# Reordering the opening, the routing and the padding of a convolution and mixture-of-experts kernel

**Trace summary.** The page is one execution under the profiler, slowest core; times in us unless marked ns, Lnnn a source line. Parts: engine busy times, 40 slices in busy tenths (PEclk is TensorE's granted clock), DMA queues, the critical chain, the costliest instruction groups (busy, mean ns, idle before and its releaser), DMA issues.

```text
span 232.3 us, 4516 instructions
## 1 busy us (share of the span) xinstructions
PE 199.5 (86%) x1186; PEld 165.4 (71%) x1186; DVE 128.1 (55%) x468; ACT 113.1 (49%) x251; POOL 125.9 (54%) x143
## 2 busy tenths in 40 slices
PE   7699989699999839797299999999999999999700
PEld 7466878589988637575288888888888888888500
DVE  5252687764787976667235555555555555555400
ACT  2477655335554113543145565655566565556200
POOL 6403025981776468066556665654257777666630
PEclk9999999859999985999979999999999999999955
DMA  6999300110111054017863444644132555521100
GB/s 190 383 389 375 100 1 13 35 38 12 45 33 46 25 142 108 15 35 222 202 181 112 126 120 106 169 135 144 48 100 73 160 151 154 154 78 44 45 24 0
DMA packets 22263, 26.34 MB, mean 113 GB/s; under 512 B 4176, under 2 KB 16980, under 8 KB 22240
## 3 DMA queue, kind: packets, MB, share of 16 engines
q1 hardware_dynamic: 17888, 17.46, 26.4%
q0 software_dynamic: 4064, 8.60, 10.9%
q10 hardware_dynamic: 288, 0.01, 0.1%
HBM read 15.84 MB, written 11.41 MB: 117 GB/s over the span
## 4 chain that ended last, share of the span: by engine, by line
PE 69%; DVE 10%; POOL 4%; issue 4%; SPq 3%; ACT 3%; DMA 1%; POOLq 1%; DVEq 0%
PE ps_y L443 13%; PE ps_gu L341 11%; PE ps_gu L417 10%; PE ps_gu L425 7%; PE ps_gu L422 7%; PE ps_h L433 7%; PE ps_z L405 4%; PE ps_y L307 3%; POOL out L1049 2%; PE ps_gu L321 1%; DMA zt<-zsa 1%; SPq L291 1%; DVE bn L683 1%; SPq L289 1%; PE ps_gu L357 1%
## 5 line engine op out<-in xcount | busy, mean ns | idle before, releaser
L1036 POOL DMA_INDIRECT zsb<-zt x38 | 37.0, 974 | 28.8 <-DMA zsb<-zt 13.2
L585 ACT ACTIVATE sg<-ps_gu,zt 128x256 f32<-128x256 f32 x76 | 36.1, 475 | 26.1 <-PE ps_gu L425 22.0
L1027 POOL DMA_INDIRECT zsa<-zr x32 | 31.9, 996 | 27.2 <-DVE zr L785 9.2
L341 PE MATMUL ps_gu<-pad,ckw 128*128 128x256 f32 x192 | 45.8, 394 | 0.0
L1049 POOL DMA_INDIRECT out<-zt x38 | 36.9, 972 | 16.0 <-issue 9.5
L443 PEld LDWEIGHTS ps_y<-wall,hT 128*128 128x128 f32 x304 | 39.5, 191 | 6.6 <-issue 3.4
L896 DVE TENSOR_TENSOR hh<-ps_gu,sg 128x512 f32<-128x512 f32 x38 | 26.3, 691 | 31.8 <-ACT sg L585 31.8
L443 PE MATMUL ps_y<-wall,hT 128*128 x304 | 40.3, 275 | 2.3 <-DVE zr L776 1.5
L341 PEld LDWEIGHTS ps_gu<-pad,ckw 128*128 128x128 f32 x192 | 37.1, 197 | 6.8 <-issue 1.4
L417 PE MATMUL ps_gu<-wall,z_lo 128*128 x76 | 38.1, 502 | 3.3 <-DVE z_lo L888 2.4
L904 DVE SCALAR_TENSOR_TENSOR zt<-ps_y,zt 128x128 f32<-128x128 f32 x76 | 23.1, 346 | 21.9 <-PE ps_y L443 21.9
(11 more groups left out here) (157 smaller groups left out, 214.9 us busy)
## 6 DMA issues: line engine op xcount, KB each, us to landing
zt<-zsb SPq DMA_DIRECT2D x38, 131.0 KB
zt<-zsa SPq DMA_DIRECT2D x38, 67.0 KB
xt<-x_rows SPq DMA_DIRECT2D x8, 256.0 KB, 7.4
ew<-gate_up_w SPq DMA_DIRECT2D x8, 256.0 KB, 6.7
xp<-x_pairs SPq DMA_DIRECT2D x8, 256.0 KB, 8.0
zsb<-nulls SPq DMA_DIRECT2D x8, 131.0 KB, 4.2
wall<-down_w SPq DMA_DIRECT2D x1, 1024.0 KB, 11.7
ckw<-conv_k SPq DMA_DIRECT2D x1, 768.0 KB, 6.0
```

What stands on the lines that cost most here:

```text
L341: last = nc.tensor.matmul(dst, ckw[:, h * BANDS + k, :], pad[n % 2][:, h * IMG:(h + 1) * IMG, below:below + PAIRS, dx:dx + WW], start=k == ...
L585: nc.scalar.activation(sg[u % 2][:, s, :], ps_gu[u % 2][:, s * N:s * N + H], ACT.Silu, scale=zt[:, u % RING, s, RSTD:RSTD + 1]).then_inc(s ...
L1027: nc.gpsimd.indirect_dma_start(zsa, bass.IndirectOffsetOnAxis(zr[:, i, SLOT_A:SLOT_A + 1].bitcast(U32), 0), zr[:, i, :], None, bounds_chec ...
L1036: nc.gpsimd.indirect_dma_start(zsb, bass.IndirectOffsetOnAxis(row[:, SLOT_B:SLOT_B + 1].bitcast(U32), 0), row, None, bounds_check=last_row ...
```

**Starting point.**

| what | value |
|---|---|
| time of the profiled execution, its span | 234.28 us, 232.3 us |
| busy: PE, VectorE, ScalarE, GpSimd | 86%, 55%, 49%, 54% |
| PE busy in 40:50, 80:90, 110:120 us | 7.71, 5.92, 5.55 of 10 us (granted clock 0.71, 0.76, 0.83) |
| PE busy in each 10 us from 120 to 210 us | 10.00 (granted clock 1.00) |
| VectorE busy in 30:40, 40:50 | 7.69, 8.00 of 10 us |
| first convolution matmul, first gate matmul of the experts | 14.52 us, 86.94 us |
| end of list A paddings' issue, seven paddings of list B (L291) | 107.36 us, 3.54 us from 107.55 us |
| last base written (L768), region bounds cast (L833) | 97.93 us, 102.54 us |
| values of the second table read by SyncE (L259) | 0.80 us from 111.33 us |

**Reference program.**

```python
x = x + relu(conv3x3(layernorm_c(x, 1e-6), kernel, groups=8) + bias)   # 16 images of 16x16, 128 channels
flat = x.reshape(-1, 128)                                              # 4096 tokens
t = layernorm_t(flat, 1e-5)
logits = t @ router_w.T                                                # 8 experts
topk_vals, topk_idx = top_k(logits, 2); topk_w = softmax(topk_vals)
g, u = t @ w_gate[e], t @ w_up[e]                                      # 128 -> 256 each
y = (silu(g) * u) @ w_down[e]                                          # 256 -> 128
out = flat + sum over the token's two experts of topk_w * y
```

**Modification.** The three products of a gate tile now run high by high, high by low, low by high, and the wait for the low part stands before the last. On VectorE the residual of a chunk's second half is taken before the previous chunk's ordering, and for the last chunk before its top two; statistics of x move ahead of the residual; the region bounds are cast inside the slots of the last chunk; the second table is computed one unit sooner; the low part of unit 0 comes ahead of the slots. SyncE issues the paddings of list B behind the first four units of the second round. In the opening, loads are reordered (convolution weights ahead of gate weights), chunk 0 is normalised before router and weights are evicted, and only two experts' weights are centred before the first convolution.

```diff
             load_x(0)
             load_x(1)
+            sp.dma_start(ckw[:], conv_k).then_inc(ck_loaded, 16)
             load_gate_up(0)
             load_gate_up(1)
-            sp.dma_start(ckw[:], conv_k).then_inc(ck_loaded, 16)
             load_xp(0)
+            load_x(2)
             load_gate_up(2)
-            load_x(2)
             load_gate_up(3)
+            load_x(3)
             load_gate_up(4)
+            load_gate_up(5)
             load_xp(1)
-            load_gate_up(5)
-            load_x(3)
...
-            for e in range(1, E):
-                sp.dma_start(zsb[bass.ds(ends_at[E + e], P), :], nulls[:]).then_inc(b_padded, 16)
...
-            load_set(U1, U2, zsa, ROW_A, tab2, 2 * TILES)
+            load_set(U1, U1 + 4, zsa, ROW_A, tab2, 2 * TILES)
+            for e in range(1, E):
+                sp.dma_start(zsb[bass.ds(ends_at[E + e], P), :], nulls[:]).then_inc(b_padded, 16)
+            load_set(U1 + 4, U2, zsa, ROW_A, tab2, 2 * TILES + 8)
...
                     pe.wait_ge(z_hi_ready, u + 1)
-                    pe.wait_ge(z_lo_ready, u + 1)
...
-                nc.tensor.matmul(dst, z_lo[u % 2][:, s, :], hi, start=True, stop=False)
+                nc.tensor.matmul(dst, z_hi[u % 2][:, s, :], hi, start=True, stop=False)
...
-                nc.tensor.matmul(dst, z_hi[u % 2][:, s, :], hi, start=False, stop=False)
+                nc.tensor.matmul(dst, z_hi[u % 2][:, s, :], lo, start=False, stop=False)
...
-                nc.tensor.matmul(dst, z_hi[u % 2][:, s, :], lo, start=False, stop=True).then_inc(gu_ready, 1)
+                if s == 0:
+                    pe.wait_ge(z_lo_ready, u + 1)
+                nc.tensor.matmul(dst, z_lo[u % 2][:, s, :], hi, start=False, stop=True).then_inc(gu_ready, 1)
...
             transpose_x(0)
-            for e in range(1, 4):
-                centre(e)
+            centre(1)
...
                 if n == 0:
-                    centre(4)
-                    centre(5)
+                    centre(2)
+                    centre(3)
...
                 if n == 0:
-                    centre(6)
-                    centre(7)
+                    for e in range(4, E):
+                        centre(e)
...
-            router_blocks()
-            weight_heads(0)
             normalise_x(0)
             act.wait_ge(pads_zeroed, 2)
             pad_both(0)
+            router_blocks()
             normalise_x(1)
-            for e in range(1, 4):
-                weight_heads(e)
+            weight_heads(0)
             act.wait_ge(bias_loaded, 16)
             add_bias(0)
+            weight_heads(1)
             for n in range(CHUNKS):
+                if n >= 2:
+                    weigh(n - 2)
                 if n + 1 < CHUNKS:
                     pad_both(n + 1)
-                if n >= 2:
-                    weigh(n - 2)
+                if n == 0:
+                    weight_heads(2)
+                    weight_heads(3)
...
+                if b == LAST:
+                    dve.wait_ge(base_ready, LAST + 1)
+                    nc.vector.tensor_copy(base_i[:], base[0:1, LAST, :]).then_inc(regions_ready, 1)
...
-                nc.vector.tensor_copy(base_i[:], base[0:1, LAST, :]).then_inc(regions_ready, 1)
...
-            weight_tails(0)
             shift_x(1)
             dve.wait_ge(pads_zeroed, 2)
             pad_odd_of_first()
-            for e in range(1, 4):
-                weight_tails(e)
+            weight_tails(0)
             stats_x(2)
+            weight_tails(1)
             stats_x(3)
...
             for n in range(CHUNKS):
-                if n >= 1:
-                    residual(n - 1, 1)
-                if n == 0:
-                    shift_x(2)
+                if n == 1:
+                    residual(0, 1)
                 if n == 2:
                     shift_x(3)
-                if n == 4:
+                if n == 3:
                     shift_x(4)
+                if 1 <= n <= 2:
+                    stats_x(2 * n + 2)
+                    stats_x(2 * n + 3)
+                    variance_x(n + 2)
                 if n == CHUNKS - 1:
                     early_table()
                 residual(n, 0)
+                if n == 0:
+                    shift_x(2)
+                    for e in range(2, E):
+                        weight_tails(e)
...
                     variance_t(n - 1)
+                    if n == CHUNKS - 1:
+                        residual(n, 1)
                     top_two(n - 1)
-                    if n == CHUNKS - 1:
+                    if n < CHUNKS - 1:
                         residual(n, 1)
                     order_pair(n - 1)
                     scale_gap(n - 1)
-                if n == 0:
-                    for e in range(4, E):
-                        weight_tails(e)
-                if 1 <= n <= 2:
-                    stats_x(2 * n + 2)
-                    stats_x(2 * n + 3)
-                    variance_x(n + 2)
+            z_tails(0)
             slots(LAST - 1)
...
             write_weights(LAST - 1)
-            z_tails(0)
             top_two(LAST)
...
                 if u == 2:
                     slots(LAST)
                     write_weights(LAST)
+                    full_counts()
                 if u == 3:
-                    full_counts()
-                if u == 4:
                     full_table()
...
+            rstd_x(3)
             half_rstd_t(0)
-            rstd_x(3)
+            rstd_x(4)
             for n in range(CHUNKS - 1):
                 dispatch(n, 0, TT // 2)
                 half_rstd_t(n + 1)
                 dispatch(n, TT // 2, TT)
-                if n == 0:
-                    rstd_x(4)
```

**Effect.** The changed kernel takes 214.01 us (median of 4 runs, 213.63 to 214.38); the kernel before took 234.25 us beside it. The ratios leave out slow executions, those over 1.5% above the fastest of the same kernel in the same rounds, while the medians given here include them, so a ratio isn't the quotient of two of these medians.

What follows compares the result with a forecast made beforehand. TensorE was taken to bound the kernel, with gains only in its waits before 120 us: 1.5 + 4.5 + 2.6 + 2.1 + 0.8 = 11.5 us, so 222 us, range 217.5 to 228.

Steps and rivals of the forecast that it cites:

- The step that failed: TensorE from 120 us on: no idle time, so reordering three products of equal shape shortens none of them there.
- The forecast's other sentence: Everything behind the second round's start: shifted, not changed.
- Convolution chunks: Two residual waits, about 3.4 us, go, plus 2.0 us of low clock; 4.5 of these 5.4 us taken.
- Opening: TensorE's 2.2 us wait for the first normalised rows: 1.5 us gained, since convolution weights load ahead of the first gate weight.
- Handover: Handover to the experts: about 0.9 us from the third residual wait and 1.7 from the low part, together 2.6 us.
- Between the rounds: TensorE's 4.5 us wait for a load: load issued at about 110.2, gaining 2.1 us, perhaps 0.8 of low clock.
- The way to the other side: Residual ahead of ordering delays VectorE, rank matmuls and scatters, low clock spreads: 234 us; slower by over 2% had chance 0.02.

**Why the prediction was wrong.**

The direction was right, the size was little more than half of what came (11.5 us forecast, 20.2 measured). The time came from three sources of like size: waits that had held TensorE in the convolution chunks, with the low clock behind one of them (6.9 us of the spans' difference), the stall between the two rounds of list A with its low clock (5.0 us), and the expert units, whose pitch fell from 3.13 to 2.95 us (5.0 us over 30 of them). The last was not foreseen at all, and it is the main cause of the miss. Between the forecast's 11.5 us and the 20.0 by which the profiled spans differ lie 8.5 us: 5.0 in the units, 2.4 in the convolution chunks, 2.1 between the rounds, 0.6 in the opening, and 1.6 less than forecast at the handover to the experts.

**The step that failed: "from 120 us on it has no idle time, and reordering three products of equal shape shortens none of them there."** The 10.00 busy microseconds of every 10 were matmul time with modelled ends, which overlap. The weight loads told the truth. The page of before had this row, in its list of the costliest groups:

```profile
L417 PEld LDWEIGHTS ps_gu<-wall,z_lo 128*128 128x128 f32 x76 | 15.0, 197 | 16.4 <-issue 16.3
```

Weight loads of the first product stood idle for 16.4 us in all, put down to "issue", and in the query for the waits of the weight loads 37 times, once for nearly every unit. Where the next weights can't load, the next product starts late: 0.36 us without a load cost 0.19 us a unit. With the new order of the products but the wait for the low part left in front, the changed kernel took 221.1 us and had 16.7 us of idle loads; with the old order, 220.6 us; with the low part as the second product, 215.4 us. So it is the wait, and one product of 0.23 us covers it. (The changed kernel itself wasn't run in these rounds; the traces show the units of the three to be 3.13, 3.13 and 2.95 us long.) Given to the kernel before alone, the new order took 5.0 us off (ratio 0.975, interval 0.963 to 0.988), and its units became 2.95 us long. The forecast's other sentence, that everything behind the second round's start is shifted and not changed, fell with it. The page "Perfetto Trace Analysis" of the Trainium skill, in its section on the most-contended engine, warns that a busy share of matmuls is no good measure of how near TensorE is to its limit and names the share of peak arithmetic and the busy share of weight loads instead. The traces agree on the weight loads: between 130 and 140 us matmuls were busy 10.00 us before and after, weight loads 8.39 us before and 9.06 after.

**Convolution chunks: forecast 4.5 us, measured 6.9.** TensorE's waits for the residual of the first chunks (1.05 and 2.29 us) went, as forecast; the 0.9 us deducted because VectorE is nearly full weren't needed, since the first six chunks now follow one another every 7.10 to 7.14 us. The low clock was sized too small: the forecast counted the 24 matmuls at 7.32 instead of 5.28 us, but the transposes and logits ahead of them ran at the low level too, so the chunk behind the 2.29 us took 10.37 us instead of 7.13, 3.2 us more (the wait is in the spacing before it). This low spell isn't in every execution of such a kernel: with the new opening alone the same two waits were followed by none. So some 3 us of the 6.9 hang on which execution is traced. Which move did it was tried: in the kernel before, the residual ahead of the ordering alone brought the first gate product from 86.94 to 81.75 us, the statistics of x moved alone to 80.39, both together to 79.86. Either does most of it. The medians of the three kernels were 229.8, 227.7 and 228.6 us.

**Opening: forecast 1.5 us, measured 2.1** at the row transposes of chunk 0. The forecast took the wait of 2.2 us for the first normalised rows and deducted 0.7, as the first gate weight might come late. It cost a wait of 0.2 us in this trace, but up to 1.1 in others with the same opening, so the deduction had its reason and the outcome had some luck; 0.5 us of the 2.1 passed earlier still, in the first 24 matmuls, which are the same in both kernels. Alone in the kernel before, the new opening showed 1.7 us at that point and no difference in the time that could be measured (ratio 0.997, interval 0.990 to 1.004).

**Handover: forecast 2.6 us, measured 1.4** up to the first gate product, of which 0.4 were lost again by unit 1's down product. The forecast took 0.9 us for the last chunk's residual, moved ahead of the top two, and 1.7 for the low part, which the first gate products no longer wait for. The second term was right where it stood alone: in the kernel before, the new order of products alone shortened the way from chunk 7's row transposes to the first gate product from 4.21 to 2.52 us. The first was worth nothing: with residual and statistics moved in the kernel before, the way from chunk 6's row transposes to the first gate product was 11.30 us instead of 11.11, because the mask comes only after the top two, which now stands behind the residual, and the rank matmul waits 1.2 us for it. In the changed kernel a wait of 1.0 us for the high part follows. VectorE's routing is the limit there: when the changed kernel's first gate products were put ahead of the rank of chunk 6, TensorE stood 2.9 us before the next low part instead, and the kernel took 216.9 us beside 216.1 for the changed one.

**Between the rounds: forecast 2.1 us and 0.8 for the clock, measured 3.8 and 1.2** (0.2 of the 1.2 is the shorter unit). The reasoning, that the landing of the second table would bind once paddings and region bounds had got out of the way of the second round's first load, was right: the load went 1.0 us behind the table. Its sum had a slip: a table written by 109.45 us and 1.1 us to read its values give a load at 110.55, not 110.2, so 1.8 us and not 2.1. Two terms were put at nothing. The flight, from the load's issue to TensorE's transposes, shrank by 1.1 us, from 3.97 to 2.91, as the load no longer follows seven paddings of 131 KB; putting them back in front alone lengthened it to 3.55 us. And the table came 0.9 us sooner, counted from the last slots' product (9.69 us instead of 10.57), with shorter units and the table computed one unit sooner. In the changed kernel, the paddings put back alone cost 1.0 us of this stretch, region bounds and table made late again alone 1.6, both 4.3.

**The way to the other side**, in which the residual ahead of the ordering holds up VectorE, the rank matmuls come later and the low clock spreads, did not come about in the changed kernel: no rank matmul of the first chunks waited, and the first six chunks kept their 7.1 us. It was no empty fear: with the residual moved alone in the kernel before, the rank matmuls of chunks 1 and 2 waited 0.6 and 0.4 us, and these chunks took 7.92 and 7.71 us. The statistics, moved too, took that away.

**What to carry to other kernels.**

A TensorE that reads 100% busy isn't proved full: look at the idle time of its weight loads, and at what each gap follows on the other engines. An operand that another engine finishes last belongs in a late product of an accumulation; here one product of cover was enough. Where two moves clear the same way, try each alone before counting both: paddings or early bounds, residual or statistics each did much of the other's work. And a wait that moves isn't a wait that is gone: the last chunk's residual came 1.2 us sooner, and the mask behind it cost 1.2 us.

**What the runs showed of the hardware.**

The low clock did not follow from the length of a stall. Behind the same two waits (about 1.0 us, then 2.29 us) TensorE ran at 1.2 GHz for most of a chunk in the trace of the kernel before, 3.2 us lost, and again with the new order of products alone (10.44 us for that chunk), and at 2.4 GHz in the kernel with the new opening alone (7.16). The page "TensorE: Matmul & The Clock Gate" of the Trainium skill, in its section "What's actually happening", calls the count of slow matmuls at a kernel's start run-variable, as the monitor runs free of the program. The traces agree at the start, where the same first 24 matmuls took 4.42 to 5.49 us in twenty traces; behind a stall they show a like variation. The executions of the kernel before spread over 7.7 us (231.4 to 239.1) while their mean clock went from 0.96 to 0.93. The changed kernel, with fewer stalls, scattered over 2.8 us in all its runs (213.63 to 216.44); that the missing stalls are the reason wasn't shown.

A unit's two loads of 67 KB took 2.45 to 3.16 us from the first one's issue to TensorE's transposes in twelve traces with no padding of list B issued just before, and 3.85 to 4.44 us in seven where the queue had just been given seven transfers of 131 KB. In one where those were issued 3.5 us earlier it was 3.55 us.
